# A sandwich layer with mixture of experts: routed gating moved to ScalarE and GpSimd, a first half batch in two units

## What was changed

- The first half batch becomes two attention units of two tiles; there are nine units in place of eight.
- The rows of tiles 0 and 1 of batch 0 (queries and maxima) are sent half by SyncE's queue and half by ScalarE's; all other rows stay with SyncE.
- In the seven units of four tiles, the eight routed experts' hidden tiles are no longer gated by VectorE. ScalarE writes tanh and then copies the product out of `psX` into one of three buffers `hc`; GpSimd multiplies the two and adds the copy, then weights as before. The shared expert's two tiles and the last unit stay as they were.
- ScalarE's copy of the transposed input waits for the end of the unit before last's second products in place of its gatings.
- All engines have new order strings (first lines shown).

```diff
-A_UNITS = [(b, HT * c, HT) for b in range(B) for c in range(2)]
+A_UNITS = [(0, 0, HT // 2), (0, HT // 2, HT // 2)] + [(b, HT * c, HT) for b in range(B) for c in range(2)][1:]
...
+COPIED = (0, 1, 2, 3, 4, 5, 6, 7)
+NC = len(COPIED)
+COPIES = 3
...
-        AKAAKAKAAMKMMTMMMMTMAMSKMSAMVAMSKMSMSVTMSMVMAMKMMSMSMSMVSMMSVMSTMAVMAMKMMSSMSVMTSMSVMAMSAMSVMSAMSVMS
-        MSVMSMSVMSMSVTMSMSMVSMAVMSAMSAMSVMSMOMSVMSSMVMSMSVMSMTSMVSMVMMSMSMOMSVMOSMHSVMSSVSMSVMSOMSVMSHMSVMST
...
     "ACT": """
-        AAAAAKAAAAAAAKAAAAAAASSVSKASASSAAAVAASSSSSSVKASASSAASAASASSSSVASASSSSSAAASASSAVSSSASASSSSSOOOOSSSVSO
...
-        CAKKAAAAKKAAATATKKAAAATKKTAAAATAAAATAOAAOOTOATTYYYTYYYTYYTKKYTOYOYOKKOTYYYYYOTOYOOYYYTTYYYYTYYTYYTYY
...
+        CAKKAAAAKKAAAATKKATAATATAKKAAATTOKKOAOAAATOHHHHTHAYYYYYTTHYHAYAAHTYYHTYYTOKKOKKAOAHOATHHAHYYYHTHOOYO
...
+        hc = sb("hc", [P, COPIES, BANK])
...
+        def copied(u, e):
+            return e in COPIED and u != LAST_U
+
+        def n_copied(u, e):
+
+            return NC * u + sum(x < e for x in COPIED) if u != LAST_U else NC * u
+
+        def n_gated(u, e):
+
+            return G * u + e - n_copied(u, e)
+
+        def hidden_copy(u, e):
+            return hc[:, n_copied(u, e) % COPIES, 0:P * O_UNITS[u][2]]
...
+        def row_sides(engine, b, i):
+
+            if b == 0 and i < HT // 2:
+                return [0] if engine == "SP" else [1]
+            return list(range(SIDES)) if engine == "SP" else []
...
+        def query_rows(queue, engine, b, g):
+
+            u = A_OF[b, 2 * g]
+            t = slice(QUARTER * g, QUARTER * (g + 1))
+            t0 = QUARTER * g - P * A_UNITS[u][1]
+            for k in row_sides(engine, b, 2 * g):
+                for block, (a, _) in enumerate(BLOCKS):
+                    row = SIDE * k + D * block
+                    queue.dma_start(QT[row:row + D, :, t], q_scr[u % 2, a, side(k)].rearrange("(h j) t -> j h t", j=D)[:, :, t0:t0 + QUARTER]
+                                    ).then_inc(s[f"q_rows{g}"], 16)
+
+        def maximum_rows(queue, engine, b, i):
+
+            for k in row_sides(engine, b, i):
+                for a in range(PARTS):
+                    row = SIDE * k + ROW_MAX + a
+                    queue.dma_start(QT[row:row + 1, :, P * i:P * (i + 1)],
+                                    nmp[HS * k:HS * (k + 1), i % 2, a, :]).then_inc(s[f"nm_rows{i % 2}"], 16)
...
-                                     ).then_inc(s[f"q_rows{g}"], 16)
+                query_rows(sp, "SP", b, g)
...
-                                     nmp[HS * k:HS * (k + 1), i % 2, a, :]).then_inc(s[f"nm_rows{i % 2}"], 16)
+                maximum_rows(sp, "SP", b, i)
...
+            def o_h(u, e, used):
+
+                if copied(u, e):
+                    k = n_copied(u, e)
+                    pool.wait_ge(s["h_copied"], after(k + 1))
+                    pool.tensor_tensor(hidden(u, e), hidden(u, e), hidden_copy(u, e), ALU.mult).then_inc(s["hp_steps"], 1)
+                    pool.wait_ge(s["hp_steps"], after(k + 1))
+                    pool.tensor_tensor(hidden(u, e), hidden(u, e), hidden_copy(u, e), ALU.add).then_inc(s["hp_done"], 1)
...
                 n = O_UNITS[u][2]
-                k = G * u + e
                 if u != LAST_U:
                     pool.wait_ge(s["cb_done"], after(16 * (u + 1)))
-                    pool.wait_ge(s["hg_done"], after(k + 1))
+                    pool.sem_inc(s["passed"], 1)
+                    if copied(u, e):
+                        pool.wait_ge(s["hp_done"], after(n_copied(u, e) + 1))
+                    else:
+                        pool.wait_ge(s["hg_done"], after(n_gated(u, e) + 1))
                     pool.tensor_tensor(hidden(u, e), hidden(u, e), weights(e, n), ALU.mult).then_inc(s["hs_done"], 1)
...
+
+            def a_rows(b, g, used):
+                if row_sides("ACT", b, 2 * g):
+                    u = A_OF[b, 2 * g]
+                    act.wait_ge(s["const_v"], after(g // 2 + 1))
+                    act.sem_inc(s["passed"], 1)
+                    act.wait_ge(s[f"q_sent{u % 2}"], after(16 * (u // 2 + 1)))
+                    query_rows(act, "ACT", b, g)
+
+            def turn_max(b, i, used):
+                if row_sides("ACT", b, i):
+                    act.wait_ge(s["const_v"], after(2))
+                    act.sem_inc(s["passed"], 1)
+                    act.wait_ge(s["nm_steps"], after(4 * (NT * b + i) + 4))
+                    maximum_rows(act, "ACT", b, i)
...
-                act.wait_ge(s["hg_done"], after(G * (u - 1)))
+                act.wait_ge(s["ye_ps"], after(G * (u - 1)))
...
                     copy(hidden(u, e), psX[:, t], ACT.Tanh, scale=0.5).then_inc(s["th_done"], 1)
-
-            follow("ACT", {"f_evac": f_evac, "f_aT": f_aT, "f_turn": f_turn, "f_ex": f_ex, "f_h": f_h,
+                if copied(u, e):
+                    act.wait_ge(s["hp_done"], after(n_copied(u, e) - COPIES + 1))
+                    copy(hidden_copy(u, e), psX[:, t], ACT.Copy).then_inc(s["x_read"], 1)
+                    act.wait_ge(s["x_read"], after(used + 1))
+                    act.sem_inc(s["h_copied"], 1)
...
             def o_h(u, e, used):
 
                 t = slice(0, P * O_UNITS[u][2])
+                if copied(u, e):
+                    return
                 if e <= E:
                     dve.wait_ge(s["th_done"], after(G * u + e + 1))
...
-                k = G * u + e
                 if u == LAST_U:
                     dve.wait_ge(s["cb_done"], after(16 * (u + 1)))
-                    dve.wait_ge(s["hg_done"], after(k + 1))
+                    dve.wait_ge(s["hg_done"], after(n_gated(u, e) + 1))
                     v.tensor_tensor(hidden(u, e), hidden(u, e), weights(e, n), ALU.mult).then_inc(s["hs_done"], 1)
```

More of the change, by code:

```diff
@@ L132 @@
     "PE": """
-        AKAAKAKAAMKMMTMMMMTMAMSKMSAMVAMSKMSMSVTMSMVMAMKMMSMSMSMVSMMSVMSTMAVMAMKMMSSMSVMTSMSVMAMSAMSVMSAMSVMS
-        MSVMSMSVMSMSVTMSMSMVSMAVMSAMSAMSVMSMOMSVMSSMVMSMSVMSMTSMVSMVMMSMSMOMSVMOSMHSVMSSVSMSVMSOMSVMSHMSVMST
-        MVMTMHMMYYMSYYTMSYHMSVMSYHMSVMSYYMSVMSHMSVMSYTYMSVMSHMSVMSYYMSVMSHMSVMSTYMSVMSYKMYSVMSHMSVMSYHMSVMSY
-        YMSTVSMKSMVOMSKSVMSMSVMAMSASVMSKMMSOMSOVMSHVSSVMSTMOSVMSHMSVMSHMSVMSHMSVMSHMSVMSYYMSYMYSMVVMOMSYTYSY
-        HSMYYSMHMYVVMSYYMSMSVMOMSYOMSHYMSVSVSMSVMSOMHMYYMSVHMSTMYYMTSVHMSMVMHMMYSMYTSMHSMVMSYYMSVMSHMSVMSYTY
@@ L138 @@
[L138 to L142, removed]
@@ L143 @@
-        EESVHSYYEWOWSWVSHYSVYYSHYSVHSYYOVOYHYYYYYYYODDDHHHYYHHHDQEEYYHYYYHEYHWHYWYWHY""",
-    "ACT": """
-        AAAAAKAAAAAAAKAAAAAAASSVSKASASSAAAVAASSSSSSVKASASSAASAASASSSSVASASSSSSAAASASSAVSSSASASSSSSOOOOSSSVSO
[L146 to L150, removed]
@@ L151 @@
-    "DVE": """
[L152 to L161, removed]
+        AKAAKAKAAKMMMTMAMKMAAMTMKSMMSMMVMSMSMSTMSMVMVMMAMSKMSMSVMSTMSVMSAMVAMKSMMSSMVSMSMTSMVSMVMSMAMVMKSMMS
@@ new lines @@
+        MSVMSMSVMSMSASMTSMVMOMVSMAVMSMSMSVMSSMMSMVSVMSMKSMVTMSMSVMSAMVMAMSMSMSVMSOMSVMOSMHSVHMSHSVMOSMHSMVTM
+        SHMVTMSASMHVMYYMSYMTYSMYYSMVMSHMSVMYSMYYMSVTMSYHMSVMYSMHYMSVMSYYMSVMSTYYMHMSVMSAMSVMSYMYSMVMSKSMVSMA
+        SMVSMSMVMSTMSVMKSMOSVMSSMKVSAMSKVSMMSVSTMVSMOMSOMSHSHVSMOVMSHMVSMHMSMHMSVMSMAMSVMSAMSVTMSYYMSVMSOMSV
+        YSYYMSVMSHMYYMSVHSMYYMYSMVOMSYOMSYHMVSHYSYVSMYYOSMTVMSHMSVTMSHMSVMSYMYTMSVMSHMSVMHMSMSMVMTSMYYSMVSMH
+        MSVMYSMYYSMVMSYTMSVMSHMSVMYSMHYMSVMSYMYSMVMSTYMSVMSHMSYMVSMHMSVMYSMHSMVMSOSMHSVSVMSYMYTSMKMSYYYVSMVS
@@ new lines @@
+        AMSVOMSOMSVMSHVSHMSOMSVMSHMSVHMSMHMSVTMSMYSMVMKSMYVMSAMSYMSYHSMVMYSMHMYYSMOMSVVSHYMVSMHYSYYTSKVSYHYS
+        YOVSYOHVSYHSYYMOSVMSHMSVTMSAMSVMSAMSVTMSHMSVMHMYSMKYMSVMSHMSVTMSYMYSVMSHMSVMYSMYYSMVSMHVSMTYYMSHMSVM
+        SHYMSVMSYMYSMVMSYYMSVTMSYYMSVMSYYSMVSMOMSVMSMSVSMSMSMMSVMSTVMSMSVMSVMSMSVMOMSOMSVMSHSVHSMOMSMVMSHMSV
+        MTSMHSMVYMSHMSYMVSMSMYYMSVMSOMSHVSMHMSVMYYMSVHYYSMYYSHVSYTSOSYOYSVHSVYSVOSHYYSHVSHYYSHVSHSVDSSDSDSVO
+        SVVSYHYSSVYDSEQEOYSVOYSEWSVHYYSYHYSVOWWSHVYHYYDYYDYDHYYYHHHHDQEEYHYYHEHYWHWYYWHYYY""",
@@ new lines @@
+    "ACT": """
+        AAAKAAAAARARKRRAAAARRRAARRTARRSTTTTASTTTTVTSSTTTTTKSRSTVRTTAARATTATTRASTSSTSTSSVSTSARSTATSKSTSSAAAAS
+        AVSTSSSSSSSSSVSSTSOSTOOOSASASSKSAASAASSAOOVSOSSOSOSSOHSHSHSOSHSSHSSVHSSSSHSSSASAHSSAHAASHSSSASSSVSSA
+        SVSSSYVSYYYSSSKSSVSSSOOOSOASKSASOOOOVSOSOSHSHSOSHSAHSHSAAASASVSSSSSSSSOOSOOHSHSOOOSOVOSSOHSSHSHOSSSS
+        HSSSSHSVYYYSYHSSSSSHSSSSSHSSHSSSVSSVSHSSHSVSHSSSSSOOVSOOSSSHOSOOOSAOSASOVSHSHSOSSHSYHYSHSAYYSSAAVSKA
+        SASSHSSHSSSHOOOSOHSHSVSOOOOSOSOHSHSOSSHSYYSYYSSSASHSAVHSKSSHSSSSHSSSSHSSHSSSVSSVSSSSVSSSSSSVSSHOOSYY
+        OYSYSOSSSVSOOOSOOSOSSHSHSOSSHSVSSHSSHSSSSSHSOOOOHSSVHSOOOSHHOSSOSOSSSOSHSHSHSHSHSVYSYSYDSYSSSOOSHSDS
+        EOEQOOSSOSHESHSOSHHVDHHHHHYYDYQYEEHHEHHYHY""",
@@ new lines @@
+    "DVE": """
+        HYHCYYYAAYCCCKAAAHAHKHAAAMAMYMMHMTMMMMKYHMMAMAMTMMYHMMMMMMMMMAMMMMMYMTMMMAMMMMMMMMMMMMKMMTMMMMMAMMAM
+        MMMMMAMMAMMMTMMMMMMMMMMMMMMMMMMMKMOMMMMMMMAMTMMMMMOMMOMMMMMOMMAMMAMMMMMAMMOMMMMMMMTMMOMMMMMMMMMMMMAM
```

(26 more changed lines are left out.)

## The computation

```python
def attention(x):                      # 16 query heads of 8, one head of keys and values
    q = rope((x @ Wq + bq).reshape(B, T, 16, 8))
    k, v = rope(x @ Wk + bk), x @ Wv + bv
    att = softmax(causal(einsum('bthd,bTd->bhtT', q, k) / sqrt(8)))
    return einsum('bhtT,bTd->bthd', att, v).reshape(B, T, C) @ Wo + bo

def experts(x):                        # 8 routed experts, the best 2 of each token, and a shared one
    combine = top_2(softmax(x @ router_w))
    routed = sum(combine[:, e] * (silu(x @ w1[e]) @ w2[e]) for e in range(8))
    shared = (silu(x @ gate) * (x @ up)) @ shared_down
    return routed + sigmoid(x @ shared_gate_w) * shared

x = x + layernorm(attention(layernorm(x)))
x = x + layernorm(experts(layernorm(x)))
```

## The kernel as it stood

| what | value |
|---|---|
| time, median of 3 runs (lowest to highest) | 732.99 us (732.63 to 735.13) |
| profiled execution, its own time / span | 740.04 us / 738.3 us |
| TensorE matmul busy | 628.8 us, 85% |
| VectorE busy | 556.0 us, 75% |
| ScalarE busy | 427.0 us, 58% |
| GpSimd busy | 254.4 us, 34% |
| a ScalarE copy of 128x512 out of `psO` | 0.596 us |

### Profiler output for the unedited kernel

One profiled execution on the slowest core, in us unless ns is written; L12 is line 12 of the kernel. 1 busy time (PEld: TensorE's weight loads), 2 busy tenths in 40 slices (PEclk: granted clock), 3 DMA queues, 4 the chain that ended last, 5 costly groups with the idle time before them and its releaser, 6 DMA issues. The chain is left out here.

```text
span 738.3 us, 13142 instructions
## 1 busy us (share of the span) xinstructions
PE 628.8 (85%) x4474; PEld 255.9 (35%) x4474; DVE 556.0 (75%) x1321; ACT 427.0 (58%) x593; POOL 254.4 (34%) x441
## 2 busy tenths in 40 slices
PE   3478778768999899898999989998999789989874
PEld 1232222212343332433333422542334224425453
DVE  3176778876877877688888968878888888758465
ACT  1225357565466667474666668377766776675421
POOL 2344133230432420533332432552522315525221
PEclk9968889988999989999999979999999999999968
DMA  7212102110301213112101034004110041040020
GB/s 218 67 54 65 41 28 78 36 42 1 136 2 48 67 55 131 37 41 98 53 22 48 19 66 168 18 20 149 46 50 23 20 132 54 1 153 10 5 79 12
DMA packets 48662, 44.17 MB, mean 60 GB/s; under 512 B 9957, under 2 KB 45267, under 8 KB 47571
## 3 DMA queue, kind: packets, MB, share of 16 engines
q1 hardware_dynamic: 48595, 43.33, 19.4%
HBM read 35.01 MB, written 7.84 MB: 58 GB/s over the span
## 5 line engine op out<-in xcount | busy, mean ns | idle before, releaser
L1148 DVE TENSOR_REDUCE nmx<-psM 128x1 f32<-128x512 f32 (+3 forms) x608 | 372.5, 657 | 79.9 <-PE psM L881 62.4
L749 ACT ACTIVATE pT<-psS 128x1024 f32<-128x1024 f32 x288 | 294.5, 1023 | 168.6 <-PE psS L906 167.0
L917 PE MATMUL psO<-pT,vx 128*32 128x512 f32 x1152 | 158.2, 624 | 1.5 <-ACT pT L749 1.4
L906 PE MATMUL psS<-QT,KT 64*128 64x512 bf16 x576 | 115.0, 396 | 21.8 <-ACT pT L749 17.1
L881 PE MATMUL psM<-KT,QT 56*128 56x512 bf16 (+3 forms) x768 | 119.4, 342 | 11.9 <-DVE nmx L1148 11.9
L666 POOL TENSOR_TENSOR hb<-hb,cb 128x512 f32<-128x512 f32 x63 | 79.3, 1269 | 128.2 <-DVEq L1251 104.6
L877 PE MATMUL psM<-tri,identb 64*128 64x128 bf16 (+2 forms) x704 | 61.4, 255 | 20.7 <-DVE nmx L1148 20.3
L962 PE MATMUL psY<-w,hb 128*128 128x128 f32 x480 | 75.4, 293 | 0.5 <-POOL hb L666 0.5
L957 PE MATMUL psX<-x2T,w 128*128 128x512 f32 (+1 forms) x128 | 71.1, 639 | 5.1 <-DVE hb L1242 3.4
L962 PEld LDWEIGHTS psY<-w,hb 128*128 128x128 f32 x480 | 62.2, 195 | 24.8 <-issue 23.2
L812 ACT ACTIVATE hb<-psX 128x512 f32<-128x512 f32 (+1 forms) x72 | 41.0, 570 | 46.2 <-PE psX L957 43.9
(11 more groups left out here) (194 smaller groups left out, 579.7 us busy)
## 6 DMA issues: line engine op xcount, KB each, us to landing
cb<-c_scr SPq DMA_DIRECT2D x7, 2304.0 KB, 10.1
QT<-q_scr SPq DMA_DIRECT2D x192, 32.0 KB
q_scr<-qp SPq DMA_DIRECT2D x8, 384.0 KB, 2.4
QT<-nmp SPq DMA_DIRECT2D x192, 2.0 KB
o_scr<-osb SPq DMA_DIRECT2D x120, 18.0 KB
xt<-x SPq DMA_DIRECT2D x8, 256.0 KB, 2.8
xr<-x SPq DMA_DIRECT2D x7, 256.0 KB, 2.8
oT<-o_scr SPq DMA_DIRECT2D x7, 256.0 KB, 3.5
```

The costliest lines, as they stand in the source:

```text
L749: nc.scalar.activation(pT[:, n % SLOTS, :, QS * r:QS * (r + 1)], psS[:, :, :].rearrange("p k (h t) -> p (k h) t", t=QS), ACT.Exp, scale=fl ...
L906: m = mm(out[k], KT[side(k), b % 2, P * kt:P * (kt + 1)], QT[side(k), :, t0:t0 + QS], start=kt < i, stop=True)
L917: m = mm(psO[32 * r:32 * (r + 1), :], vx[:, b % 2, kt, :], pT[:, n % SLOTS, HR * r:HR * (r + 1), :], start=(kt == 0), stop=(kt == i))
L1148: v.tensor_reduce(cut[:, HS * k + heads[0]:HS * k + heads[-1] + 1], max_bank(b, n)[:, 0:len(heads) * (hi - lo)].rearrange("p (h k) -> p h ...
```

## Forecast, written ahead of the run

TensorE waits at the start and is the limit later, with GpSimd and ScalarE staying below its 629 us. 733 - 7 (start) - 4 (VectorE's relief) + 2 (ScalarE's copies) = 724 us, range 713 to 734.

## Measured

Slower: a run takes 9.5% more time than it did.

The changed kernel takes 805.87 us (median of 4 runs, 799.37 to 806.68) against 734.06 us of the kernel before on the same chip: ratio 1.0947, 95% interval 1.0871 to 1.1023. It is slower by 72 us.

What follows compares the result with a forecast made beforehand.

Steps and rivals of the forecast that it cites:

- The start: Up to the first maximum matmul: narrower steps and fewer issues bring it near 27 us, 11 sooner; 7 us kept.
- the step that failed: GpSimd's gating: 112 added passes of 1.27 us, 142 us, bring it to about 400, below TensorE's 629; no term in the sum.
- VectorE: In the experts: VectorE loses 56 gatings of 0.65 us, 36 us; counted as 4 us gained through TensorE's shorter waits.
- ScalarE: 56 added copies of 0.60 us, 34 us, between exponentials; they lengthen a wait of 17.1 us by perhaps 2.
- The strongest counter-story: Copies delay exponentials, hidden tiles reach TensorE late, the start keeps nothing: about 750 us; slower was given 0.12.
- its 6 us of late hidden tiles: Hidden tiles, through three GpSimd passes (3.8 us) each, reach TensorE late; 6 us of this show at the end.
- its 11 us on ScalarE: In the dense stretches, copies delay exponentials; a third of ScalarE's 34 us shows.

## Looking back

### Why the prediction was wrong

The forecast was 724 us; the kernel takes 805.87, 72 us more than before. **The main cause is GpSimd's 112 added gating passes in its strictly ordered queue.** With those passes alone left out the changed kernel took 765.14 us, 41 less; with 112 passes over tiles of the same size, on a scratch tile that nobody reads, added to the kernel before and nothing else touched, that kernel went from 733.77 to 809.25 us, with GpSimd busy only 46% of its span.

- **The start: forecast right, and lost again.** The first maximum matmul was forecast near 27 us, 11 sooner; it came at 26.18 in place of 38.19. Seven us were to be kept. ScalarE copied out tile 3 of batch 0 11.3 us sooner, and the last tile of that batch 2.0 sooner; from batch 1 on the loss covers it. With the passes left out, the lead over the kernel before was 6.3 us at the last tile of batch 0 and still 5.8 at that of batch 1 (379.76 against 385.60); at that of batch 2 this kernel was 14.8 us behind, at that of batch 3 30.2. So about the forecast gain was there, and what the new order costs without the passes is lost in batches 2 and 3.
- **GpSimd: the step that failed.** The prediction took its busy time from 254 to about 400 us, which is right (396.5), noted that this stays "below TensorE's 629", and put the passes at nothing in its sum. But GpSimd serves TensorE with more than hidden tiles: the split keys `kp`, the attention output `aT`, the maxima and the norms stand in the same queue, and TensorE takes its own work strictly in order too. Before, TensorE waited 0.9 us in all on GpSimd's results; after, 44.4 (20.5 for `kp`, 13.0 for `aT`, 10.9 for weighted tiles). The longest wait, 11.05 us, is mostly six full-width passes (two gatings, three weightings, one of the queries) that stand in front of the splitting of the keys, with two more gatings ahead of them. With the splitting put right behind the rotation, this wait was 3.80 us, though the whole kernel, at 804.07 us, can't be told from 805.87.
- **VectorE: relieved and then stretched.** VectorE was to lose 36 us and TensorE to gain 4 from it. (The 0.65 us of a gating mixes two widths; a 128x512 one took 0.68, so 56 are 38 us.) The gating did leave it, but its busy time fell only from 556.0 to 546.1 us, and while TensorE's waits for maxima fell by 4.5 us (32.2 to 27.7), 11.2 for the router's weights stood against it. The passes stretched small operations on two tiles in SBUF, most of them steps of the router's top 2. In the changed kernel's timeline of GpSimd and VectorE:

```profile
277.57 1.32 POOL L701 TENSOR_TENSOR hb<-hb,hc 128x512 f32<-128x512 f32 x1
278.86 1.26 POOL L699 TENSOR_TENSOR hb<-hb,hc 128x512 f32<-128x512 f32 x1
```

```profile
277.80 0.18 DVE L1292 TENSOR_REDUCE red<-cand 128x4 f32<-128x32 f32 x1
278.02 0.93 DVE L1293 TENSOR_TENSOR oh<-cand,red 128x32 f32<-128x32 f32 x1
278.98 1.19 DVE L1294 TENSOR_TENSOR oh<-oh 128x32 f32<-128x32 f32 x1
```

  The last two, with two inputs, end within 0.06 us of the GpSimd pass beside them; with the passes left out they take 0.20 and 0.19 us on the mean, and all of VectorE's same 1270 instructions 520.6 us. The reduction, with one input, takes 0.19 on the mean in both kernels. The Trainium skill, page "SBUF — State Buffer", section "Who interferes with whom", says that a VectorE instruction with two SBUF inputs contends with a GpSimd instruction that reads SBUF, by ports that it calls "an exclusive lock", while `tensor_reduce` doesn't contend; the trace agrees, 0.93 and 1.19 us against 0.18. One small operation on a single tile and two constants was stretched too (line 1296, 128x4: 0.45 us on the mean against 0.17). The transposes that need the router's weights then cost TensorE 11.2 us of waiting; with the passes left out it was 1.5.
- **ScalarE: not contradicted.** Its copies were to cost about 2 us; with copies and passes left out the kernel took 1.0422 times the kernel before, with the passes alone left out 1.0423, so a cost of this size can't be told from none. The strongest counter-story had the direction right: its 6 us of late hidden tiles are in the waits (10.9 us for weighted tiles), its 11 us on ScalarE are not, and the keys and the attention output behind GpSimd's passes were not in it.
- **The clock: not in the sum.** Of the 65.3 us between the two profiled spans, 48.6 are TensorE's idle time and 16.7 longer matmul time; busy time times mean granted clock is nearly the same (628.8 x 0.941 = 592, 645.5 x 0.921 = 595). The tie is loose: with the keys' splitting moved up the matmul time was 649.2 us at 0.928. In other executions the kernel before had a mean granted clock of 0.943 to 0.964, so of the 72 us the longer matmul time is probably more than 16.7. After the wait of 11.05 us the granted clock was 0.58 for the next 6 us, where it had been 1.00.
- **The new order: not in the sum, and not neutral.** With passes and copies both left out, the kernel still took 762.85 us against 734.71, though ScalarE (427.5 us against 427.0) and GpSimd (255.8 against 254.4) had as much to do as before and VectorE 36 us less. TensorE's waits on GpSimd are 32.2 us there, where they were 0.9, which points to the places in the order. Which engine's string is at fault, and what part the split start and its third chain have in it, was not separated; the new order with the gating left on VectorE was not tried.

So of the 72 us about 41 are the passes (between the profiles with and without them: 12.9 of direct waits on GpSimd, 9.7 of waits for the router's weights, 8.5 for maxima, 10.4 of longer matmul time). The other 31 are there without the passes: the order together with the split start, whose own gain it hides, and no cost of the copies that could be measured. This division holds for the new order alone. In the old order the passes cost more (75 us as passes on a scratch tile; 819.79 us in all with the gating moved and the old order and units kept), so with them in place the new order and start are worth 14 us, though without them they lose about 30.

### What to carry to other kernels

An engine at a third of its span is not free to take work when it delivers to the limiting engine in a fixed order: ask what else stands in its queue, and how long the limiting engine may wait for that, before counting its busy time. Where all orders are strict, a pass of 1.27 us delays everything that stands behind it, twice: on its own engine and on the one that waits. Relief for an engine is worth only what the limiting engine waits for it (here TensorE waited 32.2 us for VectorE's maxima before the change, and 27.7 after it).

### What the runs showed of the hardware

- Removing half of the passes brought 31.8 us, removing the other half 8.9: in this kernel, waiting in a strict queue didn't grow in proportion to the load.
- A wait of TensorE was mostly paid for a second time. After 3.80 us of waiting the clock was 0.50 for the following 6 us, after 11.05 us it was 0.58, so shortening that wait by 7.25 us left the slow stretch behind it in place. Of the changed kernel's eleven longest waits after the start (2.58 to 11.05 us) ten were followed by a stretch at 0.50; the shortest left the clock at 1.00.
- A GpSimd multiplication of 128x512 took 1.04 us with the same tile as both inputs, and 1.27 with two different tiles. The kernel before with the cheaper passes lost as much (75 us) as the change did.
